# A one-layer transformer on one core: the second norm's transposes, the feed-forward, its last adds and the store at other slots of the round

**Profile.** One profiled execution on the slowest core, in us unless ns is written; L12 is line 12 of the kernel. 1 busy time (PEld: TensorE's weight loads), 2 busy tenths in 40 slices (PEclk: granted clock), 3 DMA queues, 4 the chain that ended last, 5 costly groups with the idle time before them and its releaser, 6 DMA issues.

```text
span 2451.4 us, 60501 instructions
## 1 busy us (share of the span) xinstructions
PE 2110.8 (86%) x16562; PEld 1476.3 (60%) x16562; DVE 1677.7 (68%) x5864; ACT 1359.9 (55%) x2625; POOL 1329.3 (54%) x2187
## 2 busy tenths in 40 slices
PE   3689888889888899888889888889988889988896
PEld 2346655666666566665666666566666656666665
DVE  5677766777666676766777777677766677667661
ACT  0356555556555566655556555556655556655563
POOL 2345665555565465665555565555565555566453
PEclk6799999999899899999999999999999999999998
DMA  3322333322233232233222333331323322223310
GB/s 87 103 74 70 85 88 95 85 79 66 81 87 95 79 85 62 85 87 94 81 80 65 86 86 97 85 89 57 87 78 97 91 78 70 82 76 95 87 38 27
DMA packets 196073, 197.21 MB, mean 80 GB/s; under 512 B 49818, under 2 KB 170778, under 8 KB 195610
## 3 DMA queue, kind: packets, MB, share of 16 engines
q1 hardware_dynamic: 189524, 175.84, 25.3%
q0 software_dynamic: 6144, 16.79, 2.6%
HBM read 37.85 MB, written 17.83 MB: 23 GB/s over the span
## 4 chain that ended last, share of the span: by engine, by line
PE 65%; SPq 14%; DMA 7%; issue 6%; DVE 4%; POOL 3%; ACT 1%; POOLq 0%; DVEq 0%; ACTq 0%
PE ffn_bank L933 11%; PE pv_bank L865 11%; PE st_bank L824 10%; PE acc_bank L953 10%; SPq L312 9%; PE s_bank L847 9%; PE front_bank L882 3%; PE front_bank L892 3%; DMA q_aug<-m_parts 3%; PE acc_bank L906 3%; DMA inv_denom<-inv_scratch 3%; SPq L339 2%; PE ffn_bank L906 2%; PE front_bank L873 2%; POOL yT L452 1%
## 5 line engine op out<-in xcount | busy, mean ns | idle before, releaser
L581 DVE CUSTOM_DVE_ANT_0 s_bank<-s_bank,mask 128x512 f32<-128x512 f32 (+3 forms) x2048 | 963.6, 510 | 423.7 <-PE s_bank L847 419.5
L508 ACT ACTIVATE prob<-st_bank 128x512 f32<-128x512 f32 x1280 | 729.3, 597 | 411.0 <-PE st_bank L824 409.8
L426 POOL TENSOR_SCALAR_AFFINE_SELECT prob<-prob 128x256 f32<-128x256 f32 (+1 forms) x1280 | 464.5, 372 | 649.8 <-ACT prob L508 641.4
L824 PE MATMUL st_bank<-q_aug,k_aug 112*128 112x128 bf16 (+3 forms) x3584 | 523.5, 252 | 184.8 <-DMA q_aug<-m_parts 150.3
L847 PE MATMUL s_bank<-k_aug,q_aug 102*128 102x512 bf16 (+3 forms) x2048 | 509.5, 311 | 68.3 <-DVE row_max L581 66.6
L824 PEld LDWEIGHTS st_bank<-q_aug,k_aug 112*128 112x128 bf16 (+1 forms) x3584 | 245.0, 100 | 391.5 <-DMA q_aug<-m_parts 159.0
L439 POOL TENSOR_TENSOR h_lo<-h_full,h_hi 128x512 fp32r<-128x512 f32 x256 | 328.5, 1283 | 272.5 <-ACT h_hi L559 271.2
L865 PE MATMUL pv_bank<-prob,v_aug 128*32 128x512 f32 (+3 forms) x4096 | 390.3, 481 | 0.2 <-POOL prob L426 0.2
L555 ACT ACTIVATE h_full<-ffn_bank,b_col 128x256 f32<-128x256 f32 x512 | 214.7, 472 | 181.3 <-PE ffn_bank L933 179.6
L933 PE MATMUL ffn_bank<-x2T_hi,w1T 128*128 128x256 f32 x1024 | 304.9, 327 | 2.7 <-ACT h_full L555 2.6
L581 DVE DVE_READ_ACCUMULATOR2_ANT row_max<- 128x1 f32 x2048 | 282.5, 138 | 0.7
(11 more groups left out here) (111 smaller groups left out, 3025.4 us busy)
## 6 DMA issues: line engine op xcount, KB each, us to landing
q_aug<-parts SPq DMA_DIRECT2D x384, 128.0 KB, 2.4
k_aug<-parts SPq DMA_DIRECT2D x384, 128.0 KB, 2.5
res<-emb SPq DMA_DIRECT2D x32, 512.0 KB, 4.7
yT<-y_raw SPq DMA_DIRECT2D x128, 128.0 KB
inv_denom<-inv_scratch SPq DMA_DIRECT2D x64, 256.0 KB
out<-res SPq DMA_DIRECT2D x32, 512.0 KB, 2.9
q_aug<-m_parts SPq DMA_DIRECT2D x384, 4.0 KB, 1.7
emb<-table,ids POOLq DMA_INDIRECT x128
```

Of the source, the lines that this page charges most:

```text
L426: pool.affine_select(out=v, in_=v, compare_op=ALU.is_ge, fill=0.0, base=0, pattern=pat, channel_multiplier=-1).then_inc(zero_done, 1)
L508: act.activation(prob[:, m, :], st_bank[n % 2][:], ACT.Exp).then_inc(exp_done, 1)
L581: ins = dve.tensor_tensor_reduce(bank_cols, bank_cols, mask[:, T - w:T], 1.0, MASKED, ALU.add, ALU.max, row_max[:, g % 2, GH * h + qb:GH * ...
L824: ins = pe.matmul(st_bank[n % 2][:, col + a - q0:col + z - q0], k_aug[0:rows, par, GH * g + h, q0:q0 + P], q_aug[0:rows, par, GH * g + h, ...
```

**Old kernel.**

| what | before |
|---|---|
| median of three runs | 2458.22 us (2455.08 to 2464.2) |
| the profiled execution: its time, its span | 2453.93 us, 2451.4 us |
| TensorE (PE) busy | 2110.8 us, 86% |
| VectorE (DVE) busy | 1677.7 us, 68% |
| ScalarE (ACT) busy | 1359.9 us, 55% |
| GpSimd (POOL) busy | 1329.3 us, 54% |
| mean granted TensorE clock | 0.918 |
| chain that ended last, by engine | PE 65%, SyncE's queue 14%, DMA 7%, issue 6%, DVE 4%, POOL 3% |

**Task.**

```python
h = take(weight, idx)                                  # 32 x 512 x 256
n = layernorm(h)
q, k, v = split(n @ W_attn.T)                          # 16 heads of 16
s = q @ k.T / 4 + slope[h] * (kpos - qpos), causal
h = h + (softmax(s) @ v) @ W_proj.T
n = layernorm(h)
h = h + relu(n @ Wq1.T + b1) @ Wq2.T + b2              # Wq: clip(round(W / (mean|W| + eps)), -1, 1)
```

**Change tried.** The X2T units go from slots 18 and 19 to 21 and 22. F1 starts at slot 23 in place of 20 and stands at every other slot; its last unit stays at 37. F2 follows each F1 by three slots, and its last unit stands at slot 0 of the next round in place of 3. The adds of b2 to the residual (GpSimd) go to 23 and 26, the residual adds (VectorE) to 33 and 1, and the store of the batch to slot 3. No instruction is added or taken away.

```diff
-X2T_SLOT = {18: 0, 19: 1}
-F1_SLOT = {20: 0, 23: 1, 25: 2, 28: 3, 29: 4, 33: 5, 35: 6, 37: 7}
-F2_SLOT = {23: 0, 26: 1, 28: 2, 31: 3, 35: 4, 38: 5, 39: 6, 3: 7}
+X2T_SLOT = {21: 0, 22: 1}
+F1_SLOT = {23: 0, 25: 1, 27: 2, 29: 3, 31: 4, 33: 5, 35: 6, 37: 7}
+F2_SLOT = {26: 0, 28: 1, 30: 2, 32: 3, 34: 4, 36: 5, 38: 6, 0: 7}
...
-B2_SLOT = {20: 0, 23: 1}
-OUT_ADD_SLOT = {32: 0, 3: 1}
-STORE_SLOT = 5
+B2_SLOT = {23: 0, 26: 1}
+OUT_ADD_SLOT = {33: 0, 1: 1}
+STORE_SLOT = 3
```

**Forecast.** TensorE was taken as the limit from slot 20 to 5 (busy 41.49 of 41.50 us), not before it. Transposes' 38 us, less 0.1 to 0.2 us a round, left about 34 us: 2492 us, range 2462 to 2524.

**Effect.** Change in run time: +4.6%.

The kernel with the change takes 2570.52 us (median of four, 2567.01 to 2577.12) against 2457.84 us: ratio 1.0458, 95% interval 1.0428 to 1.0488. That is 113 us more, three times the loss forecast and outside the range; the direction was right.

What follows compares the result with a forecast made beforehand.

Steps and rivals of the forecast that it cites:

- the gap before slot 20 would not get shorter: Stretch before slot 20, 13.85 us: without the transposes it stays as long, since slot 20 starts when a queued transfer lands.
- the transposes would cost 1.2 us a round in the full stretch: From slot 20 to 5, where TensorE is full: eight moved transposes add 1.2 us a round, 38 us over 32 rounds.
- waits on the transposes' evacuation that might go: At slot 20: waits that may go, giving back 0.1 to 0.2 us a round.
- everything else moved stays between slot 20 and slot 5, and so costs nothing: Sixteen products, adds and store stay inside slots 20 to 5; the slot-5 chain to the denominators starts no earlier.
- a lower clock would make the upper end of the loss: Emptier gap before slot 20 keeps TensorE's clock low 1 us more; the loss then nears 60 us.
- moving the feed-forward away from the restart, and ending it earlier, might gain 1 us a round over the transposes' cost: Slots 20 to 22 relieved, slot-5 chain runs ahead: about 2425 us; faster by over 0.5% was given 0.11.

**Why the loss was forecast and its size was not.**

**The outcome's causes.** The kernel became 4.6% slower (113 us). Undoing the parts one after another from the changed kernel gave the ratios 1.0348 with the first residual add ahead of VectorE's normalisation, 1.0185 with the second norm's transposes in the gap before slot 20 as well, and 1.0073 with the last product, its add and the store back too, so that only the new spread of the feed-forward was left. In us that is 27, 40, 28 and 18. The main cause is the wait for the first residual add. It lengthens slot 34 by 1.67 us in every round, half of the 3.40 us that the round grew, and 1.43 us of it are idle time of TensorE: the fifth output product needs the accumulator that the add empties, and the add comes after 1.46 us of normalisation in VectorE's program. Slots 20 to 25, with the transposes among them, make some 1.2 us of the rest (an estimate that counts each product that left them at 0.95 us). That add and that product alone, put into the kernel before, cost 1.63% (40 us). With the transposes already back, moving the add back saved 2.5% (1.0434 to 1.0185, 61 us); with them where the change put them, 1.1% (27 us). So the add's share is 27 to 61 us by what else stands in the kernel, the transposes' 6 (within the noise) to 40 us, and neither can be given one number; the interval of the run with both undone (1.0129 to 1.0242) leaves about 14 us either way.

**That the gap before slot 20 would not get shorter: right.** It was 13.85 us and is 13.97 us, with TensorE busy for 2.5 us less of it; slots 18 and 19 together took 11.12 us and take 11.27 us. SyncE's twelve transfers in front of the row maxima's parts set its length (in the kernel before, the chain that ended last stays in them from 1277.29 to 1285.85 us), and TensorE's idle time at its end grew from 4.61 to 7.19 us.

**That the transposes would cost 1.2 us a round in the full stretch: about right in size, made up otherwise.** Against the changed kernel with the transposes alone moved back, slots 21 and 22 are 0.39 and 0.48 us longer, 0.87 us together. (Slot 21 grew by 0.80 us against the kernel before, but about half of that is the low clock, which lasts into it once the first input product has left slot 20.) The first input product then waits for `x2T_lo`, and slot 23 takes 1.91 us against 1.41. Slots 24 and 25 get 0.27 us shorter, which makes 1.10 us in all. The forecast took 0.1 to 0.2 us a round off for waits on the transposes' evacuation that might go; the kernel before has no such wait of TensorE, and the change made one. Moving the transposes back saved 40 us once the wait at slot 34 was gone, close to the 38 us of the forecast.

**That everything else moved stays between slot 20 and slot 5, and so costs nothing: this is the step that failed.** It put the sixteen products, the adds and the store at nothing; what the runs showed in its place is the wait of 1.67 us a round at slot 34, and smaller losses at slots 4, 24 and 25. The step took a busy TensorE (41.49 of 41.50 us) as proof that order inside the stretch is free. The stretch was full because the inputs were ready when each product's turn came. After the change TensorE is busy 42.94 of 45.20 us there. Three places lost it:

- Slot 34. Before, the add stood at slot 32 and the product at 35; the normalisation (slot 33) came after the add and before the product. After, the add stands at 33, behind the normalisation, and the product at 34. VectorE's timeline in the changed kernel:

```profile
1290.55 0.70 DVE L581 CUSTOM_DVE_ANT_0 s_bank<-s_bank,mask 128x512 f32<-128x512 f32 x1 [1.30 <-PE s_bank L847]
1291.16 0.14 DVE L581 DVE_READ_ACCUMULATOR2_ANT row_max<- 128x1 f32 x1
1291.16 1.46 DVE L602 TENSOR_SCALAR xn<-emb,mean_var,rstd 128x256 f32<-128x256 f32 x2
1292.54 0.68 DVE L683 TENSOR_TENSOR res<-acc_bank,res 128x512 f32<-128x512 f32 x1
```

  and TensorE's product waiting for it:

```profile
1293.37 0.48 PE L953 MATMUL acc_bank<-w2T,h_hi 128*128 128x256 f32 x2 [1.43 <-DVE res L683]
```

  VectorE was idle for 1.30 us just before the maxima at the head of these rows, and its busy share is 67%: it is a matter of order, not of load. Without the normalisation the add could have begun at 1291.30 us, where the maxima end, in place of 1292.54: an estimate from these rows gives the normalisation 1.24 of the 1.43 us, and no run has the add at slot 33 ahead of it. The kernel's tables show the meeting without any trace: the normalisation's slot is 33 (`LN1_SLOT`), and in VectorE's program it stands ahead of the residual add of the same slot.

- Slot 4. The last product went from slot 3 to slot 0, and its 0.95 us did not leave the slots behind it: slots 1 to 4 shrank by only 0.4 us, because slot 4 grew from 1.89 to 2.66 us. Its projection needs `xT_lo` from VectorE, which is reached sooner by TensorE and later by VectorE, since the last residual add now stands in front of it:

```profile
1308.71 0.69 DVE L683 TENSOR_TENSOR res<-acc_bank,res 128x512 f32<-128x512 f32 x1
...
1310.09 0.69 DVE L635 TENSOR_TENSOR xT_lo<-front_bank,xT_hi 128x512 fp32r<-128x512 f32 x1
...
1310.83 0.39 PE L892 MATMUL front_bank<-wv_hi,xT_hi 128*128 128x256 f32 x1 [0.21 <-DVE xT_lo L635]
```

  The idle time on the row is short because the scores of slot 4 ran late as well, behind VectorE's maxima (0.13 us of idle time a round). The last product, its add and the store alone cost 0.32% in the kernel before and about 1.1% in the changed one.

- Slots 24 and 25. With the closer spread of the feed-forward alone they take 0.6 us more than the same work did, and in the changed kernel 0.34 us. By itself the spread cost 0.73%. TensorE's idle time there, 0.14 us a round with the spread alone, is put down to ScalarE's exponentials and relu; what sets the rest was not isolated.

**That a lower clock would make the upper end of the loss: wrong as a cause.** The granted clock was 0.96 in the stretch from slot 20 (0.95 before) and 0.935 over the whole run (0.918 before). The clock worked the other way: the kernel with the longest waits kept it, and the kernels in which a wait was taken away lost part of the gain to it. With the transposes alone moved back, the pause of about 2 us at the loop's turn was followed by half the clock every time, 0.75 us a round at slot 0. That kernel gained 1.10 us a round in slots 20 to 25 and was not faster; the rest went at slot 13, 0.63 us, of which 0.43 us are a longer wait for GpSimd's `yT` and the remainder is half the clock in 3 of 23 rounds. The Trainium skill, page "TensorE: Matmul & The Clock Gate", section "Part 1: The HAM clock gate", says that the hardware watches how busy TensorE was in a window that runs freely and does not reset with the kernel. By that rule, the same pause can cost the clock in one kernel and not in another; the traces agree, with 11 of 11 loop turns against 0 of 11. In each trace the granted clock steps only at evenly spaced instants. In the changed kernel one of them lies inside the pause at all 11 turns; with the transposes back none does, and the clock falls 0.3 to 0.9 us behind the pause's end. So what differs is where the pause falls among these instants. Why each kernel's turns keep falling on the same side stays open.

**That moving the feed-forward away from the restart, and ending it earlier, might gain 1 us a round over the transposes' cost: half there.** Slot 20 shrank by 1.83 us for a product that takes 0.95 us at the full clock, a gain of 0.88 us, of which 0.41 us went back into slot 21. The earlier last product and store gained nothing: in the kernel before they cost 0.32%. It was too small to turn the result.

The Trainium skill, page "Perfetto Trace Analysis", section "Optimizing Scalar/DVE Operations", notes that ScalarE and VectorE can cause bubbles on other engines without being saturated. The trace agrees (67% busy, 41.6 us of TensorE's waiting for one of its adds); with the add alone put back ahead of the normalisation this wait was gone, and no instruction had to be split.

**What to carry to other kernels.**

In a program with fixed slots, a busy engine does not make order inside its full stretch free: for every unit that moves, name its producer and read what stands ahead of that producer in its own engine's slot, because an operation in the same slot (here 1.46 us of normalisation ahead of a 0.68 us add) is added to the wait. Count the slots between an add that empties an accumulator and the next product into it before and after; going from three to one, with the normalisation now ahead of the add, cost 40 us by itself, and two slots with the add ahead of it had no such wait. Moving work out of a gap that a queue of transfers sets gains nothing there (13.85 and 13.97 us) and costs its time elsewhere.

**What the runs showed of the hardware.**

Effects of parts did not add up in time although they did in their own slots: the add's 1.67 us a round was worth 27 us or 61 us of 2458, by whether the transposes stood at 21 or at 18. Part of the difference is TensorE's clock after pauses of about 2 us: it stayed full after 11 of 11 in one kernel and was halved after 11 of 11 in another. Transposes of f32 follow the clock like the other products: four took 1.05 us at half of it and 0.59 us at full.
